# Matmuls of a token mixer issued by halves of the array's columns, its transposes in twos

### What does this kernel compute?

```python
def _dht2d(x):                      # _cas(n) is the n x n matrix cos + sin
    y = jnp.einsum('bhwc,cd->bhwd', x, _cas(C))
    return jnp.einsum('vw,bhwd->bhvd', _cas(W), y)
xh = _dht2d(x).reshape(B, H, W, nb, bs)
xn = jnp.roll(jnp.flip(xh, axis=(1, 2)), shift=(1, 1), axis=(1, 2))
o1k = relu(0.5 * (xh @ w1a + xn @ w1b) + b1[0])      # 8 blocks of 16 channels
o1n = relu(0.5 * (xn @ w1a + xh @ w1b) + b1[1])
o2k = 0.5 * (o1k @ w2a + o1n @ w2b) + b2[0]
o2n = 0.5 * (o1n @ w2a + o2k @ w2b) + b2[1]
y = (o2k + o2n).reshape(B, H, W, C)
y = jnp.sign(y) * jax.nn.relu(jnp.abs(y) - SPARSITY)
return _dht2d(y) / (W * C) + x
```

### What was edited?

In slots 12 to 15 the products of `forward_tokens`, `backward_channels`, `first_product` and `backward_tokens` are each split in two: one with the first 64 columns of its weight, into PSUM partitions 0 to 63, and one with the last 64 columns, into partitions 64 to 127, with the same moving operand. `second_product` has that form already and stays. In all other slots the products stay whole. The transposes of `turn` stay whole as well, but in slot 12 those of images 1 and 2 are issued together, in slot 14 those of images 3 and 4, and none in slots 13 and 15. All waits stay with their steps. ACT, DVE, POOL and SP run the same instructions in the same order as before.

```diff
+WHOLE, BY_HALVES = (slice(0, C),), (slice(0, C // 2), slice(C // 2, C))
+def array_columns(slot):
+    between = mixes(job_at(slot, 0)) and by_age(slot, 4, 3) is None
+    return BY_HALVES if between else WHOLE
+def turned_at(job):
+    if 0 < job.image < BATCH // 2 + 1:
+        return (job.image, job.image + 1) if job.image % 2 else ()
+    return (job.image,)
...
+            def product(parts, out_rows, weights, moving):
+                for own in parts:
+                    mm = nc.tensor.matmul(out_rows[own], weights[:, own], moving, start=True,
+                                          stop=True)
+                return mm
...
-                    mm = nc.tensor.matmul(sums_and_differences[:, :, at:at + pairs],
-                                          rows[:, i, tile, :],
-                                          halves(views["forward"][:, 2 * at:2 * (at + pairs)]),
-                                          start=True, stop=True)
+                    mm = product(parts, sums_and_differences[:, :, at:at + pairs],
+                                 rows[:, i, tile, :],
+                                 halves(views["forward"][:, 2 * at:2 * (at + pairs)]))
...
-                nc.tensor.matmul(b[:, 0:SUMS], mixer[:, 0], z[:, half(job), 0:SUMS],
-                                 start=True, stop=True)
-                nc.tensor.matmul(b[:, SUMS:FREQ], mixer[:, 1], z[:, half(job), SUMS:FREQ],
-                                 start=True, stop=True).then_inc(w_psum, 1)
+                product(parts, b[:, 0:SUMS], mixer[:, 0], z[:, half(job), 0:SUMS])
+                product(parts, b[:, SUMS:FREQ], mixer[:, 1],
+                        z[:, half(job), SUMS:FREQ]).then_inc(w_psum, 1)
...
-                    mm = nc.tensor.matmul(g_bank(job)[:, tile * C:(tile + 1) * C],
-                                          y[:, half(job), tile * TILE:(tile + 1) * TILE],
-                                          views["cas"], start=True, stop=True)
+                    mm = product(parts, g_bank(job)[:, tile * C:(tile + 1) * C],
+                                 y[:, half(job), tile * TILE:(tile + 1) * TILE], views["cas"])
...
                 if mixes(back3):
-                    turn(back3)
-                    backward_tokens(back3)
+                    for i in turned_at(back3):
+                        turn(Job(MIXER, i))
+                    backward_tokens(back3, parts)
```

More of the change, by code:

```diff
@@ L779, in mix_last, with forward_tokens @@
                 mm.then_inc(last_mixed, 1)
-            def forward_tokens(job):
+            def forward_tokens(job, parts):
                 i = job.image
@@ L791, in forward_tokens, with first_product @@
                     pairs = HALF[tile]
-                    mm = nc.tensor.matmul(sums_and_differences[:, :, at:at + pairs],
-                                          rows[:, i, tile, :],
-                                          halves(views["forward"][:, 2 * at:2 * (at + pairs)]),
-                                          start=True, stop=True)
+                    mm = product(parts, sums_and_differences[:, :, at:at + pairs],
+                                 rows[:, i, tile, :],
+                                 halves(views["forward"][:, 2 * at:2 * (at + pairs)]))
                     at += pairs
                 mm.then_inc(z_psum, 1)
-            def first_product(job):
+            def first_product(job, parts):
                 i = job.image
@@ L833, in second_product, with backward_channels @@
                 mm.then_inc(y_psum, 1)
-            def backward_channels(job):
+            def backward_channels(job, parts):
                 i = job.image
@@ L865, in turn, with backward_tokens @@
                                         ident)
-            def backward_tokens(job):
+            def backward_tokens(job, parts):
                 i = job.image
@@ L871, in backward_tokens @@
                 for tile in range(TILES):
[L872 to L875, removed]
+                    mm = product(parts, result_bank(job)[:, tile * TILE:(tile + 1) * TILE],
+                                 g[:, half(job), tile, :],
+                                 views["backward"][:, tile * TILE:(tile + 1) * TILE])
                 mm.then_inc(back_psum, 1)
@@ L901, in slot @@
                 this, back1, back2, back3 = (job_at(now, k) for k in range(4))
+                parts = array_columns(now)
                 mean_pair, variance_pair = (completed_pair(job_at(now, k)) for k in (5, 6))
@@ L905, in slot @@
                 if mixes(this):
-                    forward_tokens(this)
+                    forward_tokens(this, parts)
                 if attends(back1) and not is_plain(back1) and back1 != LAST:
@@ L929, in slot @@
                 if mixes(back3):
-                    backward_channels(back3)
+                    backward_channels(back3, parts)
                 if mixes(back2) and not by_age(now, 4, 3):
@@ L933, in slot @@
                 if mixes(this):
-                    first_product(this)
+                    first_product(this, parts)
                 if attends(this) and not is_plain(this):
```

### Where does the old version spend its time?

One profiled execution on the slowest core, in us unless ns is written; L12 is line 12 of the kernel. 1 busy time (PEld: TensorE's weight loads), 2 busy tenths in 40 slices (PEclk: granted clock), 3 DMA queues, 4 the chain that ended last, 5 costly groups with the idle time before them and its releaser, 6 DMA issues.

```text
span 108.6 us, 2853 instructions
## 1 busy us (share of the span) xinstructions
PE 100.9 (93%) x1008; PEld 87.7 (81%) x1008; DVE 70.3 (65%) x282; ACT 63.6 (59%) x186; POOL 55.2 (51%) x107
## 2 busy tenths in 40 slices
PE   5799999999999999999889799998899999999990
PEld 4488898988898799988669598875899999999670
DVE  1117687786877787773534879797576956665761
ACT  5036985928643776646426595867566557667520
POOL 1108500000888598885004264669998997753300
PEclk9999999999999999999999999999999999999999
DMA  2898800000000000000000000000000010011122
GB/s 73 245 348 227 329 12 6 0 3 0 3 0 6 0 0 0 6 0 0 0 6 0 0 12 0 0 0 6 0 0 0 0 48 31 26 48 51 48 68 77
DMA packets 3182, 4.57 MB, mean 42 GB/s; under 512 B 480, under 2 KB 2400, under 8 KB 3168
## 3 DMA queue, kind: packets, MB, share of 16 engines
q1 hardware_dynamic: 2160, 2.61, 7.3%
q10 hardware_dynamic: 1008, 1.78, 5.0%
HBM read 3.34 MB, written 1.05 MB: 40 GB/s over the span
## 4 chain that ended last, share of the span: by engine, by line
PE 77%; DVE 5%; POOL 4%; ACT 4%; DMA 3%; issue 3%; POOLq 1%; SPq 0%; DVEq 0%
PE banks L732 10%; PE banks L634 8%; PE banks L726 8%; PE banks L706 7%; PE banks L673 6%; PE banks L663 5%; PE banks L829 4%; PE banks L690 4%; PE banks L847 4%; DMA xt_in<-in_x_t 3%; PE banks L792 3%; PE banks L646 3%; PE banks L616 3%; PE banks L872 2%; PE banks L808 2%
## 5 line engine op out<-in xcount | busy, mean ns | idle before, releaser
L533 POOL TENSOR_SCALAR hidden<-first,ident_columns 64x260 f32<-64x260 f32 x16 | 19.7, 1230 | 18.6 <-DVE first L1241 17.7
L982 ACT ACTIVATE probs<-negated,lowest 128x256 f32<-128x256 f32 x48 | 23.9, 499 | 6.9 <-DVE negated L1139 6.8
L481 POOL TENSOR_TENSOR probs<-probs,inverse 128x256 f32<-128x256 f32 x30 | 17.9, 614 | 16.0 <-DVE inverse L1153 15.6
L990 ACT ACTIVATE probs_t<-banks 128x512 f32<-128x512 f32 x22 | 13.1, 595 | 9.9 <-PE banks L706 9.8
L732 PE MATMUL banks<-probs_t,v 128*128 128x256 f32 x56 | 15.2, 395 | 0.0
L1153 DVE RECIPROCAL inverse<-total 128x1 f32<-128x1 f32 x48 | 7.6, 160 | 10.3 <-ACT probs L982 9.8
L706 PE MATMUL banks<-ident_columns,probs 128*128 128x128 f32 x88 | 13.3, 273 | 0.0
L1139 DVE TENSOR_SCALAR_CACHE_REDUCE negated<-banks 128x256 f32<-128x256 f32 x32 | 12.1, 416 | 0.6 <-issue 0.2
L706 PEld LDWEIGHTS banks<-ident_columns,probs 128*128 128x128 f32 x88 | 10.5, 141 | 0.8 <-POOL probs L481 0.2
L732 PEld LDWEIGHTS banks<-probs_t,v 128*128 128x128 f32 x56 | 9.8, 190 | 1.2 <-issue 0.2
L1145 DVE TENSOR_SCALAR_CACHE_REDUCE negated<-banks,v 128x256 f32<-128x256 f32 x16 | 7.1, 482 | 4.7 <-PE banks L673 4.6
(11 more groups left out here) (122 smaller groups left out, 208.6 us busy)
## 6 DMA issues: line engine op xcount, KB each, us to landing
out<-stream SPq DMA_DIRECT2D x7, 128.0 KB, 2.0
rows<-in_x_rows ACTq DMA_DIRECT2D x1, 768.0 KB, 6.2
xt_in<-in_x_t SPq DMA_DIRECT2D x1, 512.0 KB, 5.3
constants<-in_constants SPq DMA_DIRECT2D x1, 450.0 KB, 5.6
layer<-in_layer ACTq DMA_DIRECT2D x1, 256.5 KB, 3.6
xt_in<-in_x_t SPq DMA_DIRECT2D x2, 128.0 KB, 3.6
xt_in<-in_x_t SPq DMA_DIRECT2D x1, 256.0 KB, 4.4
rows<-in_x_rows ACTq DMA_DIRECT2D x1, 256.0 KB, 4.7
```

The lines of the kernel that those rows point to most:

```text
L481: pool.tensor_tensor(probs[:, half(job), tile, :], probs[:, half(job), tile, :], inverse[:, at, tile:tile + 1].to_broadcast([TILE, TOKENS] ...
L533: pool.tensor_scalar(halves(hidden[HC:C, half(job), side]), strided(first[own, half(job)], SUMS, -SUMS, SUMS), column["b1n"][own], 0.0, AL ...
L982: nc.scalar.activation(probs[:, half(job), tile, :], negated[:, half(job), tile, :], ACT.Exp, bias=lowest[:, half(job), tile:tile + 1], sc ...
L990: nc.scalar.activation(flat(probs_t[:, half(job)]), probs_t_bank, ACT.Copy).then_inc(probs_t_ready, 1)
```

### How long did it take before?

| | us |
|---|---|
| median of 3 runs | 110.05 |
| the runs | 113.64, 109.73, 110.05 |
| the profiled execution's own time | 110.37 |
| span of its trace, first to last instruction | 108.6 |
| PE busy in it | 100.9 (93%) |
| POOL busy in it | 55.2 (51%) |

### What was expected?

PE was taken to set the pace in slots 12 to 15. Fewer form changes 0.61, plus cheaper passes 0.10, less waits 0.10, saved 0.61 us, for a median of 109.4 us from 110.05; range 108.9 to 110.4.

### What happened to the run time?

Run time went down by 0.51%.

The changed kernel took 109.68 us in the median of 19 runs, the kernel before 110.25 us in the median of 19; the ratio is 0.9949 with an interval of 0.9926 to 0.9973, that is 0.56 us less (0.30 to 0.82). The forecast was 109.4 us, a saving of 0.61, which lies in that interval. Executions of either kernel differ by some 4 us, and the ratios here leave out those that lie more than 1.5% above the fastest of their kernel.

The account below looks back on a forecast made before the run.

Parts of the forecast that it names:

- PE bounds the slots: Slots 12 to 15: PE is busy for all 2.79 us of a slot, so time taken from it shortens the kernel.
- The losses are changes of form: Slots 12 to 15: switching PE between 128 and 64 columns loses 0.15 in and 0.15 or 0.19 out.
- the rival by which the losses are the second product's own: Losses of 0.15 and 0.19 come from the second product's wait or small weights; time stays 110.05 us; chance 0.08.
- 0.61 from the forms: Slots 12 to 15: changes of form cost 1.36 us before and 0.75 after, saving 0.61.
- 0.10 from the passes: Slots 12 to 15: four pairs of half passes take 0.44, four whole passes 0.45; 16 blocks save 0.10 us.
- 0.10 for image 4's wait: Slot 14: image 4's transposes wait for image 2's `add_turned` of slot 13, costing 0.1 us, between 0 and 0.2.
- the best sum: Largest saving reckoned: 0.61 + 0.16 from passes + 0.13 from a free entry into L634 = 0.90 us.
- The entry from 64 to 32 columns: Slot 16, into L634: now entered from 64 instead of 128 columns, priced at 0.13 us, at the other end 0.
- POOL and `y` just fit: Slots 12 to 15: POOL needs 2.56 of 2.65 us an image; `y` takes 1.18, just when PE arrives, up to 0.1 lost.
- The slower rival: Halves sharing their operand, or their loads, don't run side by side: pairs take 0.22, not 0.11; 116.4 us; chance 0.04.

Follow-up runs that it names:

- a kernel that goes further: Against the changed kernel: whole transposes grouped in slots 11, 13 and 15, halves up to slot 17; chain 17.66 us, ratio to before 0.9920.

### Why was the prediction right?

- **PE bounds the slots, and time taken from it there reaches the end.** Right as far as the span goes: the stretch and the chain are both 0.72 shorter, and the rest of the span is as long as before. The sum had nothing for the time outside the span, which grew by some 0.2.
- **The losses are changes of form, 0.15 in, 0.15 or 0.19 out.** Right. L852 at 0.44 with the same waits, the 0.15 ahead of and behind each group of transposes, and the two parts that give 0.15 and 0.01 alone and 0.72 together speak for it, and against the rival by which the losses are the second product's own. The gap of 0.12 to 0.18 in PEld at each change fits what the prediction called work in flight running out before new weights are loaded: loads that otherwise start 0.11 ahead start with their passes.
- **0.61 from the forms.** Borne out piece by piece: the changed chain has five losses of 0.15, in its 1.48, 0.59, 0.62 and twice 1.47, which are the 0.75 of the sum. **0.10 from the passes** was sized a little low: with the forms so read, the stretch is 1.36 of forms and 9.81 of passes before, 0.75, 0.03 and 9.67 after, so 0.14. **0.10 for image 4's wait** was high, it was 0.03. The net of 0.61 thus became 0.72. Three slips in the working touch no term: the 64 passes belong to 32 products (16 steps of two), a slot issues 40 or 44 passes, and without a price for the entry into L634 the saving would be 0.13 higher, as the best sum has it, not lower.
- **The time** of 109.68 us is near to the 109.4, and the 0.56 gained near to the 0.61, partly by luck: 0.11 too little in the sum stood against 0.2 outside the span, and two repeats of the comparison showed no gain at all.
- **The entry from 64 to 32 columns** was taken as 0.13, with 0 as the other end. L659 still takes 1.01: it costs the same as from 128. The Trainium skill's rule that a change of tiling mode drains the engine ("TensorEngine Tiling (Array Packing)", Key Properties) agrees with this.
- **POOL and `y` just fit.** Right in slots 12 to 15: the chain there is PE alone. The margin of `y` gave way only in slot 16 of a kernel that goes further, and there by ACT's order, which the prediction had not looked at.
- **The slower rival**, halves that don't overlap, is excluded for these products: a pair starts each 0.11. That their shared operand does no harm had been argued from L634 and is now shown. The rule of the Trainium skill behind that rival ("TensorE: Matmul & The Clock Gate", Part 3, loads overlap only with matmuls of another row group) does not hold for these halves, which all use 128 rows: the eight loads of the first product run from 37.31 to 37.78, while its passes run from 37.42 to 38.03.

### What carries over to other kernels?

Look in the chain for pieces of the same kind that take longer behind another kind: here 0.34 us a slot stood between two forms of the array, and neither form was slow by itself. The sign was a gap in the loads of weights with nothing waited for. Such a loss goes away only if all that lies between runs in one form, so a single whole-array step left in each slot gives nearly all of it back; what can't change form cheaply (here transposes, which take twice the passes by halves) is put together. Count passes before turning one operation into another, and look at which engine's order comes next: when PE came sooner, ACT's queue was late.

### What did the runs show of the hardware?

At a change between 128, 64 and 32 columns PE's loads of weights paused for 0.12 to 0.18 us, and what followed came 0.13 to 0.19 later than within a form. A pair of passes by halves started each 0.11, as one whole pass does.

PE started passes of one half of the array ahead of earlier ones of the other half in its program, as shown above, so the description of the kernel before, by which each engine keeps strictly to the order written, does not hold for PE; issuing all lower halves first cost only 0.15 us over 16 steps.

In the first 14 us, the same passes of PE took up to 1.8 times as long in one execution of the changed kernel as in another. The granted clock is 1.00 (2.4 GHz) in the records of both (windows of 6.20 to 10.10 and of 6.70 to 11.70 us), and what makes the passes take longer was not tried. These are eight passes of L688 in the two chains:

```profile
6.26 1.09 PE banks L688 x8
```

```profile
6.71 2.00 PE banks L688 x8
```
